# Splitting all twenty activations of a job into a rounded and a low part

**Profile.** One profiled execution on the slowest core, in us unless ns is written; L12 is line 12 of the kernel. 1 busy time (PEld: TensorE's weight loads), 2 busy tenths in 40 slices (PEclk: granted clock), 3 DMA queues, 4 the chain that ended last, 5 costly groups with the idle time before them and its releaser, 6 DMA issues.

```text
span 786.2 us, 10206 instructions
## 1 busy us (share of the span) xinstructions
PE 715.5 (91%) x2848; PEld 462.7 (59%) x2848; DVE 560.5 (71%) x1761; ACT 461.6 (59%) x1205; POOL 220.4 (28%) x193
## 2 busy tenths in 40 slices
PE   2899998479999898989999999999999999999997
PEld 1445544257657465656657566666575657576764
DVE  1677776447677869696958895788677968785642
ACT  0355455156647576665657765676566657666663
POOL 1234341013323223232322331332223222333321
PEclk9999999789999999999999999999999999999999
DMA  6610000064927190918265456546564655568390
GB/s 245 155 28 13 13 14 0 0 147 97 199 67 155 22 200 1 191 30 170 52 129 106 108 113 129 106 96 126 107 128 102 120 113 122 109 126 173 88 208 13
DMA packets 53511, 81.08 MB, mean 103 GB/s; under 512 B 6162, under 2 KB 18900, under 8 KB 53076
## 3 DMA queue, kind: packets, MB, share of 16 engines
q1 hardware_dynamic: 53172, 78.99, 47.4%
q10 hardware_dynamic: 288, 1.51, 0.5%
HBM read 76.28 MB, written 4.19 MB: 102 GB/s over the span
## 4 chain that ended last, share of the span: by engine, by line
PE 58%; DVE 20%; issue 10%; ACT 6%; POOL 4%; DMA 2%; POOLq 0%; SPq 0%; DVEq 0%
PE bank L885 11%; PE bank L897 7%; PE bank L899 6%; PE bank L898 6%; DVE hid L678 5%; PE bank L787 4%; PE bank L819 4%; PE bank L882 3%; DVE u L696 3%; PE bank L802 3%; PE bank L876 3%; PE bank L877 3%; ACT bank L528 2%; PE bank L887 2%; PE bank L963 2%
## 5 line engine op out<-in xcount | busy, mean ns | idle before, releaser
L457 POOL TENSOR_TENSOR hid_lo<-hid,hid_hi 128x512 fp32r<-128x512 f32 x112 | 145.3, 1297 | 397.5 <-ACT hid_hi L537 397.5
L528 ACT ACTIVATE bank<-bank,b 128x512 f32<-128x512 f32 x256 | 167.2, 653 | 99.3 <-PE bank L899 98.3
L678 DVE TENSOR_TENSOR hid<-bank,spread 128x512 f32<-128x512 f32 x256 | 174.7, 683 | 37.2 <-ACT bank L528 26.5
L897 PE MATMUL bank<-xh,w1l 128*128 128x512 f32 x320 | 169.5, 530 | 5.7 <-DVE hid L678 5.5
L696 DVE SCALAR_TENSOR_TENSOR u<-st,aexp,bank 128x2 f32<-128x2 f32 x512 | 106.6, 208 | 82.0 <-ACT st L541 80.6
L541 ACT ACTIVATE st<-u 128x2 f32<-128x2 f32 x512 | 103.9, 203 | 101.8 <-DVE u L696 100.8
L885 PE MATMUL bank<-hid,w 128*128 128x512 f32 x320 | 163.3, 592 | 0.0
L899 PE MATMUL bank<-xh,w1h 128*128 128x512 f32 x320 | 127.8, 399 | 0.0
L898 PE MATMUL bank<-xl,w1h 128*128 128x512 f32 x320 | 127.3, 398 | 0.0
L537 ACT CAST hid_hi<-hid 128x512 fp32r<-128x512 f32 x160 | 97.2, 607 | 0.0
L897 PEld LDWEIGHTS bank<-xh,w1l 128*128 128x128 f32 x320 | 61.3, 192 | 49.1 <-issue 23.2
(11 more groups left out here) (92 smaller groups left out, 895.6 us busy)
## 6 DMA issues: line engine op xcount, KB each, us to landing
spread<-gates SPq DMA_DIRECT2D x256, 256.0 KB, 9.6
w<-W SPq DMA_DIRECT2D x2, 1280.0 KB, 7.4
xin<-X SPq DMA_DIRECT2D x8, 256.0 KB, 2.8
res<-X SPq DMA_DIRECT2D x16, 128.0 KB, 3.6
gates<-gateT SPq DMA_DIRECT2D x16, 128.0 KB, 2.2
out<-res SPq DMA_DIRECT2D x16, 128.0 KB, 4.1
rope<-ropes ACTq DMA_DIRECT2D x1, 1024.0 KB, 5.2
dtab<-Dtab ACTq DMA_DIRECT2D x1, 448.0 KB, 6.4
```

Of the source, the lines that this page charges most:

```text
L457: nc.gpsimd.tensor_tensor(hid_lo[:, n % NPB], hid[:, n % NSB], hid_hi[:, n % NPB].bitcast(F32), ALU.subtract).then_inc(lo_pool, 1)
L528: nc.scalar.activation(act_out, hid_ps[n % NHP][:], ACT.Silu, bias=b1[:, j:j + 1]).then_inc(silu_ready, 1)
L678: nc.vector.tensor_tensor(hid[:, n % NSB], hid_ps[n % NHP][:], spread[:, r // GC % NGB, r % GC], ALU.mult).then_inc(gated_ready, 1)
L897: nc.tensor.matmul(first[:], w1l[:, cols], xh[q % 2][:], start=True, stop=False)
```

**Timings so far.**

| what | before |
|---|---|
| median of 3 runs | 789.19 us (788.8 to 789.63) |
| the profiled execution, its time / its span | 788.0 us / 786.2 us |
| TensorE matmul busy | 715.5 us (91%) |
| VectorE busy | 560.5 us (71%) |
| ScalarE busy | 461.6 us (59%) |
| GpSimd busy | 220.4 us (28%) |
| mean granted TensorE clock | 0.981 of full speed |
| chain that ended last | PE 58%, DVE 20%, issue 10%, ACT 6%, POOL 4% |

**Reference program.**

```python
def ffn(x):                       # 64 routed experts of 32 hidden values, 8 chosen; 2 shared ones of 256
    probs = softmax(xf @ router_w + router_b); tw, ti = top_k(probs, 8); tw = tw / sum(tw)
    routed = sum_e( cw[:, e] * (silu(xf @ w1[e] + b1[e]) @ w2[e] + b2[e]) )   # cw: weight, 0 if not chosen
    shared = sum_s( silu(xf @ sw1[s] + sb1[s]) @ sw2[s] + sb2[s] )
    return routed + shared
x = x + attention(layernorm(x))
x = x + ffn(layernorm(x))
x = x + scan(layernorm(x))        # state = tanh(state * exp(A) + Bu_t), token by token; y = C state + D x
x = x + ffn(layernorm(x))
```

**Patch.** All twenty activations of a job are split; the low parts of chunks 0, 5, 10 and 15 are VectorE's and the other sixteen GpSimd's. Before, VectorE had those of chunks 0, 2 and 3. ScalarE casts every activation, and the plain fp32 second product is gone.

```diff
-SPLIT = (0, 1, 2, 3, 5, 7, 10, 12, 15, 17)
-LO_POOL = (1, 5, 7, 10, 12, 15, 17)
-LO_DVE = tuple(j for j in SPLIT if j not in LO_POOL)
+LO_DVE = (0, 5, 10, 15)
+LO_POOL = tuple(j for j in range(NH) if j not in LO_DVE)
...
                     if j in LO_POOL:
                         n = q * NH + j
-                        pool.wait_ge(hi_ready, nth(SPLIT, q, j))
+                        pool.wait_ge(hi_ready, n + 1)
...
             def high_part(s):
                 for q, j in behind(s, HI_LAG):
-                    if j in SPLIT:
-                        n = q * NH + j
-                        if n >= NPB:
-                            act.wait_ge(used, n - NPB + 1)
-                        wait_hidden(act, q, j)
-                        nc.scalar.copy(hid_hi[:, n % NPB], hid[:, n % NSB]).then_inc(hi_ready, 1)
+                    n = q * NH + j
+                    if n >= NPB:
+                        act.wait_ge(used, n - NPB + 1)
+                    wait_hidden(act, q, j)
+                    nc.scalar.copy(hid_hi[:, n % NPB], hid[:, n % NSB]).then_inc(hi_ready, 1)
...
                     if j in LO_DVE:
                         n = q * NH + j
-                        dve.wait_ge(hi_ready, nth(SPLIT, q, j))
+                        dve.wait_ge(hi_ready, n + 1)
...
-                if j in SPLIT:
-                    high, low = hid_hi[:, n % NPB], hid_lo[:, n % NPB]
-                    pe.wait_ge(hi_ready, nth(SPLIT, q, j))
-                    nc.tensor.matmul(y[:], w2l[:, cols], high, start=(j == 0), stop=False)
-                    nc.tensor.matmul(y[:], w2h[:, cols], high, start=False, stop=False)
-                    if j in LO_POOL:
-                        pe.wait_ge(lo_pool, nth(LO_POOL, q, j))
-                    else:
-                        pe.wait_ge(lo_dve, nth(LO_DVE, q, j))
-                    nc.tensor.matmul(y[:], w2h[:, cols], low, start=False, stop=False).then_inc(used, 1)
+                high, low = hid_hi[:, n % NPB], hid_lo[:, n % NPB]
+                pe.wait_ge(hi_ready, n + 1)
+                nc.tensor.matmul(y[:], w2l[:, cols], high, start=(j == 0), stop=False)
+                nc.tensor.matmul(y[:], w2h[:, cols], high, start=False, stop=False)
+                if j in LO_POOL:
+                    pe.wait_ge(lo_pool, nth(LO_POOL, q, j))
                 else:
-                    wait_hidden(pe, q, j)
-                    nc.tensor.matmul(y[:], w2[:, cols], hid[:, n % NSB], start=False, stop=False).then_inc(used, 1)
+                    pe.wait_ge(lo_dve, nth(LO_DVE, q, j))
+                nc.tensor.matmul(y[:], w2h[:, cols], low, start=False, stop=False).then_inc(used, 1)
```

**Predicted.** From about 165 us to the end TensorE was taken as busiest, ordering the work except where routing and the scan hold it up. Shorter products minus 16, waits plus 7: 789 - 16 + 7 = 780 us, range 766 to 797.

**Effect.** The kernel now needs 4.8% more time.

| | before | after |
|---|---|---|
| median | 789.0 us (788.51 to 789.63, 4 runs) | 825.7 us (823.9 to 831.16, 4 runs) |
| ratio, 95% interval | 1 | 1.0475 [1.0433, 1.0517] |
| the profiled execution, its time / its span | 788.0 / 786.2 us | 831.16 / 829.4 us |
| TensorE matmul busy | 715.5 us | 729.0 us |
| VectorE busy | 560.5 us | 593.0 us |

The kernel became 4.75% slower, 36.7 us. The profiled execution is the longest of its four, so sums from its trace lie some 5 us above the median.

The account below looks back on a forecast made before the run.

Parts of the forecast that it names:

- A product of 0.86 us becomes one of 0.69 us, and 60% of the 27 us, 16 us, reaches the end.: TensorE's second product: 160 conversions save 0.17 us each, 27 us of work; about 60%, 16 us, expected to shorten the kernel.
- The waits give back 7 us.: TensorE's idle time before the low product grows from 9.9 us to some 20 us; 7 us given back for waits.
- Not full, but a low part must fit in almost every slot.: GpSimd: 256 low parts of 1.297 us, 332 us of some 610; each must fit slots of about 1.9 us.
- VectorE's one more low part per job, mostly in its slack.: VectorE: one more low part per job, 11 us in all, most of it expected in its slack.
- The way to the other side: ScalarE casts between tanh steps delay scan and low parts: 35 us lost against 27 saved, 797 us; slower had chance 0.28.

**Why the prediction was wrong.**

The forecast was 780 us, 9 us less than before; the kernel took 825.7 us, 36.7 us more. The main cause is GpSimd's added low parts, 112 before and 256 after at about 1.3 us each. Without those of the ten chunks that had been plain, and with everything else of the change in place, the kernel took 780.75 us, 1.3% less than before (interval 0.9% to 1.8%); with them it took 825.7 us, 4.75% more. By the ratios to the kernel before that is 48 us. The loss stands where VectorE routes the next job while TensorE needs low parts: of the 20 slots of a job, the stretches of TensorE's work that begin with slots 13 to 18 grew by 51.7 us over the 16 jobs with the added low parts and by 5.6 us without them; the rest of the job shrank, by 10.3 and 14.9 us.

- **A product of 0.86 us becomes one of 0.69 us, and 60% of the 27 us, 16 us, reaches the end.** The durations held: the three products still take 0.23 us each. The gain exists too: the run without the added low parts, which pays for the casts, took 10 us less than before (7 to 14 us by its interval). That is some 40% of the 27 us, and it holds none of the added low parts' waits, so it is to be set beside the 16 us and not beside the net 9. In the change itself the loss hides it.
- **The waits give back 7 us.** This is the step that failed: where 7 us were put, the added low parts alone cost 48. It failed in kind, not only in size. It scaled TensorE's idle time before the low product with the number of such products, from 9.9 to some 20 us. That idle time became 40.9 us, and even it is not the account: when chunk 10's low part was moved from VectorE to GpSimd, and chunk 3's the other way, TensorE's waits for VectorE's low parts fell from 25.4 to 1.7 us, others grew, and the time stayed at 826.48 us. Of the 25.4 us, 15.7 are also there without GpSimd's added low parts, in a run faster than the kernel before the change. What was left out is what GpSimd's work does to VectorE. First, the rounded input of the next job now stands in GpSimd's queue behind a new low part; VectorE's waits for it went from 3.1 to 20.1 us, and everything behind it in VectorE's queue starts later. Putting it ahead of the low part brought about 14 us (814.49 us). Second, VectorE's own operations became longer: the same 1,777 instructions are busy 593.0 us with GpSimd's added low parts and 567.0 us without. TensorE also waits for GpSimd's low parts themselves, 15.1 us with the added ones, nearly all of it in slots 13 to 18, and 2.6 us without; no run separates this from the way through VectorE.
- **"Not full, but a low part must fit in almost every slot."** GpSimd was indeed not full: busy 49% of the span. Its share of busy time said nothing of the harm, which came from where in its queue the low parts stand, which engine waits behind them, and which VectorE operations run beside them.
- **VectorE's one more low part per job, mostly in its slack.** 11 us of work were forecast; VectorE's busy time grew by 32.5 us. About 12 us of that are the 16 added low parts (44.7 - 32.8 us), the rest other operations that got longer. One of these, the layer norm xn (25.9 to 33.1 us), is as long without GpSimd's added low parts.
- **The way to the other side was ScalarE: 160 casts between tanh steps, 797 us.** A wrong reason for the side that came true. With all the casts and nothing else added the kernel took 793.07 us, a ratio of 1.003 with an interval of 0.9996 to 1.0064.

Two ways in which GpSimd's work reaches VectorE were told apart by letting GpSimd fill a spare tile, 1382 ns of writing without reading, in place of the added low parts. That took 811.1 us: about 30 us of the 48 come from GpSimd's time, its queue and its writing, and about 18 us from its reading, each within some 7 us. With the fills the last gate multiply, which has two inputs in SBUF, was at 425 ns as before the change (618 ns after it); xns, the layer norm in front of the scan, a tensor_scalar with one tile as input, was at 752 ns, against 626 ns in the change and 340 ns without the added work. The change's own trace shows the same record by record: the 16 xns instructions during which GpSimd was at work had a mean of 912 ns, the other 16 of 340 ns.

The Trainium skill, in "SBUF — State Buffer", section "Who interferes with whom", says that GpSimd's ports are VectorE's second pair: a VectorE instruction with two SBUF inputs contends with a GpSimd instruction that reads SBUF and not with one that only writes it, a tensor_scalar in a two-port mode contends with GpSimd, and the one that comes second "fully blocks". The trace agrees: the gate multiply took 425 ns with the fills and 618 ns with the subtractions, xns 340 ns without the added work and 752 ns with the fills, and the low part of the input, which has two SBUF inputs, 1394 ns when it was made to start beside a GpSimd subtraction. That xns runs in a two-port mode is inferred from this; no trace shows the mode.

TensorE's clock took part in the loss. Its mean in the profiled executions fell from 0.981 to 0.947, and one 10 us stretch after the change, behind one in which TensorE was busy 6.62 of 10 us, was granted 0.50 (1.2 GHz) and got through 26 matmuls where a stretch at full clock has 53; the kernel before had 0.83 and 41 at the same place. The mean was 0.956 with chunk 10's low part moved, 0.971 with the rounded input ahead, 0.970 without the added low parts. Between the profiled executions with and without the added low parts, 50.7 us apart in span, the same 3,008 matmuls were busy 729.0 and 700.6 us, and TensorE was without a matmul for 100.4 and 78.1 us: 28 us are longer matmuls and 22 us idle time (the ends of matmuls are modelled, so the split is rough). No run held the clock, so how much of the longer matmuls would be left at full clock, and what made the clock fall, stays open.

**What to carry to other kernels.**

Before an engine that looks idle is given more work, look for what stands behind that work in its queue and who waits for it: 28% busy said little, one small operation queued behind a 1.3 us one said much. Count GpSimd work also as a charge on the VectorE operations beside it, here those that read two SBUF tiles and the tensor_scalar xns. A named wait that disappears without a gain, as TensorE's 25.4 us did, is where a delay shows; look for the cause upstream.

**What the runs showed of the hardware.**

- The same VectorE instruction had a mean of 340 ns with GpSimd's added work left out, 486 ns in the kernel before, 626 ns in the change and 752 ns with GpSimd's fills (xns, tensor_scalar, 128x128 f32).
- Taking away a wait can lengthen the operation behind it: the low part of the input went from 760 to 1394 ns when its wait for GpSimd fell from 20.1 to 3.4 us.
- A GpSimd fill of 128x1536 f32 took 1382 ns, a GpSimd subtraction of two 128x512 tiles 1303 ns.
- ScalarE took 160 more casts of 608 ns at a cost of 0.3% of the time, not clear of zero.
